# Two gate transfers, and another order of copies, scores, weight splits and last evictions, in a nine-step attention kernel

## The chip, the cores and the metric

The kernel runs on the 8 cores of one Trainium2 chip, each with an eighth of the batch and with no traffic between the cores. A core has five engines with a queue of instructions each: TensorE (matmuls; PE in the profile, PEld for its weight loads), VectorE (DVE), ScalarE (ACT), GpSimd (POOL) and SyncE (SP, which here only issues DMA transfers). They meet through semaphores. The metric is the device time in microseconds of the slowest core, lower is better. TensorE's clock has two levels, 1.2 and 2.4 GHz; the profile gives the granted clock as a share of full speed.

## The reference

64 images of 3 x 96 x 96 become 36 tokens each of width 256. One residual attention follows, with rotary positions, and then a residual layer of eight attention experts, each over all tokens, weighted per token by two of eight gates. In short:

```python
h = patches @ W.T + b                                  # 64 x 36 x 256
h = h + attention(layernorm(h), w_qkv, w_out, b_out)   # 16 heads of 16, rotary
x = layernorm(h)
r = relu(layernorm(x @ rW1.T + rb1) * ln_g + ln_b)
probs = softmax(r @ rW2.T + rb2)                       # 8 experts
gates = top-2 of probs, divided by their sum, zero elsewhere
for e in range(8):
    q, k, v = (heads(x @ w[e].T + bias[e]) for w, bias in (qW,qb), (kW,kb), (vW,vb))
    o = softmax(q @ k.T / 4) @ v
    h = h + gates[e] * (o @ oW[e].T + ob[e])
```

## The kernel before

A core has 8 images, 288 tokens (TOK), held with the features on the partitions in two chunks of 128 (KC). The work goes in nine **steps**: step 0 is the plain attention, steps 1 to 8 are the experts (LAST is 8). A step's attention goes through four **pairs** of images. Each engine has a program of its own, written out by hand; the order of a queue is the order of the code, and semaphore counts join the engines. The names of the functions are alike on all engines, so that `normalize` on VectorE is what TensorE's `subtract_maxima` or `values` waits for or feeds.

The chain of a pair: TensorE multiplies masked keys and queries for bounds on the rows (`maxima`, L454, tile mxb), VectorE reduces them (`reduce_max`, L989, rowmax), GpSimd spreads them along a diagonal (`spread_max`, L1298, maxdiag), TensorE puts their negative into the bank of the scores (`subtract_maxima`, L465, scb) and adds the scores on top (`scores`, L477). ScalarE takes the exponentials (L789, probs), TensorE multiplies them by V and sums them up (`values`, L511 and L499, valb), VectorE divides (`normalize`, L1002 and L1015). In the order before, TensorE's queue has for pair p: subtract maxima of p, maxima of p+1 (at the last pair those of pair 0 of the next step), scores of p, values of p-1, and then a share of other work.

That other work: during step s TensorE projects q, k and v of step s+1 with L333, from hi and lo halves of inputs and weights (`proj`). ScalarE writes the queries (QB, QM, L716 and L718), VectorE masks the keys (`prepare_k`, KM, L980). V is turned by TensorE (`turn_v`, L405) and copied out of PSUM, V of steps 3 and later by VectorE (`copy_v`, L995, four instructions), of steps 0 to 2 by ScalarE (L780). Weights are split by ScalarE (hi) and GpSimd (lo, `split_w`, L1289). Late in step s the output projection of step s-1 runs; VectorE evicts it with bias and gate (`gate_out`, L1038) and GpSimd adds it into h (`add_out`, L1268), in step s+1. The last step's own output is projected, evicted, gated, added and stored in three parts (`project_last_out`, ScalarE's L915 for the first half, VectorE's `finish` and GpSimd's L1341 and L1344). The gates go through a DRAM bounce; `load_gate` broadcasts one expert's gates to all partitions (L253 is the common DMA line of SyncE).

## Time and profile before

| | us |
|---|---|
| median of 3 runs (lowest, highest) | 193.24 (192.66, 195.54) |
| the profiled execution, whole | 192.29 |
| its span on the slowest core, core 4 | 189.7 |
| spans of the eight cores | 184.5 to 189.7 |
| mean granted clock of the eight cores | 0.982 to 0.998 |

The span goes from the first to the last instruction of one core. The rows further down are of core 4 unless a sentence says otherwise. A row of the timeline gives the start, the length, the engine, the line, the operation with its tiles, how many instructions stand together, and in brackets the engine's idle time ahead of it and what ended that; "issue" means that the profile shows nothing that was waited for.

### The profile page before, as it was taken

What the parts mean: (1) busy time and instruction counts of PE and PEld (TensorE: products, weight loads), DVE (VectorE), ACT (ScalarE), POOL (GpSimd) and SP (SyncE); (2) the same over time, 40 slices, a digit from 0 to 9 for tenths busy, and PEclk for the clock granted to TensorE, in tenths of its full rate; (3) what the DMA queues carried; (4) which work ended last, traced back from release to release, by engine and by line L of the source; (5) the groups of instructions that cost most, each with busy time, mean ns of one, the idle gap of its engine ahead of it and who ended that gap; (6) DMA issues with size and microseconds to landing.
All of it is one profiled execution on the core that took longest, in us unless ns stands there. A gap on an engine that the chain in (4) does not pass through costs nothing.

```text
span 189.7 us, 8996 instructions; the slowest of 8 cores (184.5 to 189.7 us)
## 1 busy us (share of the span) xinstructions
PE 169.6 (89%) x3952; PEld 138.2 (73%) x3952; DVE 134.0 (71%) x302; ACT 114.8 (61%) x247; POOL 115.6 (61%) x141
## 2 busy tenths in 40 slices
PE   6779997888989999999998998999999699998980
PEld 6769874567778776777786886778878578876670
DVE  0003776658436687999976789979989747999791
ACT  3013764845796699966777776579677807752220
POOL 8200355820222247758699889999969917954831
PEclk9999999999999999999999999999999969999996
DMA  5839980000000230320312331222321401220002
GB/s 116 239 89 247 282 342 9 5 5 0 3 0 3 66 107 12 106 59 19 100 59 70 59 87 59 59 62 46 99 59 59 90 3 35 65 61 3 3 3 62
DMA packets 7061, 13.54 MB, mean 71 GB/s; under 512 B 1256, under 2 KB 2800, under 8 KB 7024
## 3 DMA queue, kind: packets, MB, share of 16 engines
q1 hardware_dynamic: 6592, 12.09, 22.9%
q10 hardware_dynamic: 432, 0.88, 1.9%
q8 instruction: 31, 0.51, 1.1%
q14 instruction: 6, 0.05, 0.1%
HBM read 12.67 MB, written 0.30 MB: 68 GB/s over the span
## 4 chain that ended last, share of the span: by engine, by line
PE 63%; DVE 13%; ACT 8%; DMA 5%; issue 5%; POOL 3%; ACTq 1%; DVEq 0%; POOLq 0%
PE proj L333 27%; PE scb L477 7%; PE valb L511 5%; DMA xpix<-in_pixels 5%; PE scb L465 4%; PE valb L499 4%; ACT VP L780 4%; PE proj L405 4%; PE mxb L454 3%; DVE KM L980 3%; DVE rsum L1002 3%; DVE rowmax L989 3%; PE valb L333 2%; POOL maxdiag L1298 2%; PE valb L617 1%
## 5 line engine op out<-in xcount | busy, mean ns | idle before, releaser
L1298 POOL TENSOR_TENSOR maxdiag<-rowmax,ct 128x288 bf16<-128x288 f32 x72 | 48.1, 689 | 45.7 <-DVE rowmax L989 45.2
L1002 DVE RECIPROCAL rsum<-valb 128x144 f32<-128x144 f32 x35 | 36.8, 1050 | 4.5 <-PE valb L499 4.3
L789 ACT ACTIVATE probs<-scb 128x576 f32<-128x576 f32 x36 | 23.5, 654 | 26.7 <-PE scb L477 26.6
L989 DVE TENSOR_REDUCE rowmax<-mxb 128x8 f32<-128x288 f32 x72 | 29.5, 452 | 14.3 <-PE mxb L454 14.0
L333 PE MATMUL proj<-x_hi,w_hi 128*128 128x288 f32 x84 | 27.5, 327 | 0.9 <-ACT VP L780 0.5
L1289 POOL TENSOR_TENSOR w_lo<-wx,w_hi 128x512 fp32r<-128x512 f32 x21 | 26.5, 1278 | 0.6 <-ACT w_hi L760 0.5
L477 PE MATMUL scb<-QM,kf 32*36 32x72 f32 x1152 | 24.7, 222 | 0.3 <-issue 0.3
L333 PE MATMUL proj<-x_lo,w_hi 128*128 128x288 f32 x84 | 24.8, 295 | 0.0
L333 PE MATMUL proj<-x_hi,w_lo 128*128 128x288 f32 x84 | 24.6, 293 | 0.0
L980 DVE TENSOR_SCALAR KM<-kf,ct 128x288 bf16<-128x288 f32 x32 | 19.5, 651 | 4.6 <-ACT kf L727 3.8
L780 ACT ACTIVATE VP<-proj 36x256 f32<-36x256 f32 x48 | 19.1, 398 | 4.0 <-PE proj L405 3.4
L477 PEld LDWEIGHTS scb<-QM,kf 32*36 32x36 f32 x1152 | 19.2, 108 | 1.5 <-issue 1.1
L333 PEld LDWEIGHTS proj<-x_hi,w_hi 128*128 128x128 f32 x84 | 15.7, 187 | 5.8 <-issue 3.6
L465 PE MATMUL scb<-maxdiag,same_slot 128*128 128x288 bf16 x72 | 16.5, 296 | 3.3 <-POOL maxdiag L1298 2.4
L499 PE MATMUL valb<-probs,ct 128*32 128x144 f32 x280 | 16.7, 294 | 1.7 <-issue 1.7
L511 PE MATMUL valb<-probs,VP 128*32 128x36 f32 x1152 | 16.8, 201 | 0.3 <-DVE rvar L1125 0.3
L718 ACT ACTIVATE QM<-proj,qbm,ct 128x288 f32<-128x288 f32 (+1 forms) x32 | 16.6, 575 | 0.0
L511 PEld LDWEIGHTS valb<-probs,VP 128*32 128x32 f32 x1152 | 12.8, 111 | 4.2 <-ACT probs L789 1.1
L333 PEld LDWEIGHTS proj<-x_lo,w_hi 128*128 128x128 f32 x84 | 15.8, 188 | 0.1
L333 PEld LDWEIGHTS proj<-x_hi,w_lo 128*128 128x128 f32 x84 | 15.8, 188 | 0.0
L454 PEld LDWEIGHTS mxb<-KM,QB 32*64 32x64 bf16 x576 | 7.7, 104 | 9.3 <-issue 8.5
L454 PE MATMUL mxb<-KM,QB 32*64 32x72 bf16 x576 | 11.6, 197 | 1.9 <-issue 1.9
(167 smaller groups left out, 315.0 us busy)
## 6 DMA issues: line engine op xcount, KB each, us to landing
wx<-in_wqkv SPq DMA_DIRECT2D x15, 256.0 KB, 2.7
wx<-in_wqkv SPq DMA_DIRECT2D x3, 768.0 KB, 12.3
wo<-in_wout SPq DMA_DIRECT2D x8, 256.0 KB, 2.8
gate_all<-gate_dram SPq DMA_DIRECT2D x8, 144.0 KB, 3.8
w<-in_w_attn SPq DMA_DIRECT2D x2, 512.0 KB, 7.1
xpix<-in_pixels ACTq DMA_DIRECT2D x1, 432.0 KB, 9.9
tokw<-in_tok_W SPq DMA_DIRECT2D x1, 384.0 KB, 8.2
ct<-in_table SPq DMA_DIRECT2D x1, 375.0 KB, 10.0
```

Source lines behind the costliest of these rows:

```text
L333: last = mm(o, lhsT, rhs, start=(k == 0), stop=(k == len(pairs) - 1))
L454: last = mm(pair_columns(mxb[slot(j), c, 0:NH * T])[:, g, i], QB[at, s % 2, g, n], KM[at, s % 2, g, :, image(n)], start=True, stop=True)
L465: mm(scb[:, c, 0:NH * T], same_slot[:], maxdiag[:, k % 2, c].rearrange("p h t -> p (h t)"), start=True, stop=False)
L477: last = mm(pair_columns(scb[positions(j), c, 0:NH * T])[:, g, i], kf[at, s % 2, g, image(n)], QM[at, s % 2, g, :, image(n)], start=False, ...
L499: last = mm(o[tile(x, g), HT:2 * HT].rearrange("p (c i t) -> p c i t", c=KC, i=2), const("ones_slot"), probs[:, k % 2].rearrange("k c (g x ...
L511: last = mm(o[tile(x, g), image(2 * c + i)], VP[:, s % 2, 2 * p + i, g * HH + 2 * c + x].rearrange("k d j -> k (d j)"), probs[:, k % 2, c, ...
L780: last = act_f(dst, src, ACT.Copy)
L980: last = v.tensor_scalar(KM[:, s % 2, chunks, x, tokens], kf[:, s % 2, chunks, tokens], xmask[:, x:x + 1], None, ALU.mult)
L989: v.tensor_reduce(rowmax[:, k % 2, c], mxb[:, c, 0:NH * T].rearrange("p (h t) -> p h t", t=T), AX, ALU.max)\
L1002: v.reciprocal(rsum[:, k % 2], (bank[2] if at_end else valb[k % 2])[:, HT:2 * HT]).then_inc(S["rsum_ready"], 1)
L1289: g_.tensor_tensor(w_lo[:, t], wx[:, (s - 1) % WQ, t], w_hi[:, t], ALU.subtract).then_inc(S["w_lo_ready"], 1)
L1298: g_.tensor_tensor(maxdiag[:, k % 2, c], rowmax[:, k % 2, c].unsqueeze(2).to_broadcast([P, NH, T]), const("negdiag").unsqueeze(1).to_broad ...
```

## The change

- **Gates.** The six transfers of the gates of experts 2 to 7 (counted from 0) become two of three rows each: rows 2 to 4 after exponentials 17, rows 5 to 7 after exponentials 27 (`load_gates`). The gates share semaphores accordingly.
- **Step 0.** On TensorE the values of pair 0 and of pair 1 both come in pair 1's place; VectorE normalizes pair 0 ahead of the reduction of pair 3; ScalarE copies the second half of V in two pieces behind the exponentials of pairs 1 and 2, and splits step 2's weights (`split_w(2, ·)`) behind the table load for the square root and not between the exponentials.
- **Step 1.** ScalarE copies the first half of V whole, ahead of the first exponentials.
- **Steps 3 and 4** (`KEYS_LATE`). The maxima of the next step's pair 0 come behind the scores of pair 3 and the turning of V on TensorE, and VectorE makes its four copies of V ahead of reducing them.
- **Step 8.** The maxima of the next pair come ahead of the subtraction. The outputs of steps 6 and 7 are evicted with their bias by ScalarE (`hold_out`) into a part of xpix, and GpSimd multiplies by the gates and adds (`add_held`), for step 6 ahead of spreading the maxima of pair 2; VectorE's `gate_out` is gone there. The last output's parts get PSUM banks 0, 1 and 3 and `project_last_out(2)` waits for no eviction.

```diff
@@ SyncE
+            def load_gates(lo, hi, exps=0):
...
+                load(gate_all[:, lo:hi], gate_dram[lo:hi].partition_broadcast(P), gate_loaded[lo])
...
-            load_gate(2, 17)
+            load_gates(2, 5, 17)
...
-            load_gate(3, 22)
...
-            load_gate(4, 27)
+            load_gates(5, 8, 27)
             load_out(6, 28)
-            load_gate(5, 29)
             load_out(7, 30)
-            load_gate(6, 31)
-            load_gate(7, 32)
@@ TensorE, attend
-                    if (s, p) != (0, PAIRS // 2):
+                    ahead = s == LAST or (s, p) == (0, PAIRS // 2)
+                    if not ahead:
                         subtract_maxima(s, p)
                     if p + 1 < PAIRS and not late_maxima:
                         maxima(s, p + 1)
-                    elif 1 <= s < LAST and p + 1 == PAIRS:
+                    elif 1 <= s < LAST and p + 1 == PAIRS and s not in KEYS_LATE:
                         maxima(s + 1, 0)
...
+                    if ahead:
                         subtract_maxima(s, p)
                     scores(s, p)
                     for f in early.get(p, ()):
                         f()
+                    if p + 1 == PAIRS and s in KEYS_LATE:
+                        maxima(s + 1, 0)
...
-                    if p:
+                    if (s, p) == (0, 1):
+                        values(0, 0)
+                        values(0, 1)
+                    elif p and (s, p) != (0, 2):
                         values(s, p - 1)
@@ TensorE, end
-            project_last_out(2, ("half_kept", 1))
+            project_last_out(2)
@@ ScalarE
+            def hold_out(s, g):
...
+                act.wait_ge(S["out_done"], s * UNITS + g + 1)
+                act_f(held[:, s - LAST + 2, g], proj[g][:, 0:TOK], ACT.Identity, bias=obias[:, s - 1, g:g + 1], scale=1.0)\
+                    .then_inc(S["out_read"], 1)
...
-            attend(0, {0: [lambda: keep_vt(0, 1)], 1: [lambda: copy_v(0, 1), lambda: split_w(2, 0)],
-                       2: [lambda: split_w(2, 1)], 3: [lambda: split_w(2, 2)]})
+            attend(0, {0: [lambda: keep_vt(0, 1)], 1: [lambda: copy_v(0, 1, (0,))], 2: [lambda: copy_v(0, 1, (1,))]})
             load_table(ACT.Sqrt)
+            split_w(2, 0)
+            split_w(2, 1)
             square(1, 0)
             root(1, 0)
+            split_w(2, 2)
...
-            copy_v(1, 0, (0,))
+            copy_v(1, 0)
             attend(1, {
-                0: [lambda: copy_v(1, 0, (1,)), lambda: keep_q(1, 1), lambda: keep_k(1, 1), router_bias,
+                0: [lambda: keep_q(1, 1), lambda: keep_k(1, 1), router_bias,
...
+            hold_out(LAST - 2, 0)
+            hold_out(LAST - 2, 1)
+            attend(LAST, {1: [lambda: hold_out(LAST - 1, 0)], 2: [lambda: hold_out(LAST - 1, 1)]})
@@ VectorE
-                    elif s < LAST:
+                    elif s < LAST and s not in KEYS_LATE:
                         reduce_max(s + 1, 0)
...
                         work[p] += [lambda: copy_v(s + 1, 0), lambda: copy_v(s + 1, 1)]
+                        if s in KEYS_LATE:
+                            work[p].append(lambda: reduce_max(s + 1, 0))
...
             reduce_max(0, 2)
+            normalize(0, 0)
             reduce_max(0, 3)
-            normalize(0, 0)
@@ GpSimd
+            def add_held(s):
+                b = held[:, s - LAST + 2]
+                pool.wait_ge(gate_loaded[s - 1], 16)
+                for g in range(KC):
+                    pool.wait_ge(S["out_read"], (s - 1) * UNITS + g + 1)
+                    g_.tensor_tensor(b[:, g], b[:, g], gate_all[:, s - 1], ALU.mult).then_inc(S["held_gated"], 1)
+                    pool.wait_ge(S["held_gated"], (s - LAST + 2) * UNITS + g + 1)
+                    pool.wait_ge(S["out_added"], (s - 1) * UNITS + g + 1)
+                    g_.tensor_tensor(h[:, g], b[:, g], h[:, g], ALU.add).then_inc(S["out_added"], 1)
...
-                    if s > 3 and p == (3 if s == 4 else 1):
+                    if 3 < s < LAST and p == (3 if s == 4 else 1):
                         add_out(s - 2)
+                    if s == LAST and p == 0:
+                        add_held(s - 2)
...
-            add_out(LAST - 1)
...
+            add_held(LAST - 1)
```

On VectorE at the boundary of steps 4 and 5 the queue had, with the reduction (rowmax) of step 5's first maxima ahead of the copies of V (VP):

```order
L980 TENSOR_SCALAR KM<-kf,ct 128x288 x2
L1002 RECIPROCAL rsum<-valb 128x144
L1015 TENSOR_TENSOR OT<-valb,rsum 128x2x72
L989 TENSOR_REDUCE rowmax<-mxb 128x8 x2
L995 COPY VP<-proj 36x2x128 x4
L1002 RECIPROCAL rsum<-valb 128x144
```

and there now stands in VectorE's queue, at the same place:

```order
L997 TENSOR_SCALAR KM<-kf,ct 128x288 x2
L1019 RECIPROCAL rsum<-valb 128x144
L1032 TENSOR_TENSOR OT<-valb,rsum 128x2x72
L1012 COPY VP<-proj 36x2x128 x4
L1006 TENSOR_REDUCE rowmax<-mxb 128x8 x2
L1019 RECIPROCAL rsum<-valb 128x144
```

The four copies have moved ahead of the reduction. On TensorE at the same boundary, before, with scb the bank of the scores and the L405 matmuls the turning of V:

```order
L465 MATMUL scb<-maxdiag,same_slot 128x288 x2
L454 MATMUL mxb<-KM,QB 64x2x36 x16
L477 MATMUL scb<-QM,kf 36x2x36 x16
L405 MATMUL proj<-ct,VT 100x128 x8
L511 MATMUL valb<-probs,VP 32x36 x16
L499 MATMUL valb<-probs,ct 32x144 x4
```

and on TensorE at the same place now:

```order
L466 MATMUL scb<-maxdiag,same_slot 128x288 x2
L478 MATMUL scb<-QM,kf 36x2x36 x16
L406 MATMUL proj<-ct,VT 100x128 x8
L455 MATMUL mxb<-KM,QB 64x2x36 x16
L512 MATMUL valb<-probs,VP 32x36 x16
L500 MATMUL valb<-probs,ct 32x144 x4
```

The maxima have moved behind the scores and the turning of V. On GpSimd in step 8, before, from the last split of attention outputs (o_lo) to the last output's multiplication by its gates:

```order
L1283 TENSOR_TENSOR o_lo<-OT,o_hi 128x576
L1298 TENSOR_TENSOR maxdiag<-rowmax,ct 128x288 x6
L1268 TENSOR_TENSOR h<-gated,h 128x288 x2
L1298 TENSOR_TENSOR maxdiag<-rowmax,ct 128x288 x2
L1268 TENSOR_TENSOR h<-gated,h 128x288 x2
L1341 TENSOR_TENSOR gated<-gated,gate_all 128x2x144
```

and on GpSimd in step 8 now, where xpix is the place that ScalarE evicts to:

```order
L1307 TENSOR_TENSOR o_lo<-OT,o_hi 128x576
L1322 TENSOR_TENSOR maxdiag<-rowmax,ct 128x288 x4
L1296 TENSOR_TENSOR xpix<-xpix,gate_all 128x288
L1299 TENSOR_TENSOR h<-xpix,h 128x288
L1296 TENSOR_TENSOR xpix<-xpix,gate_all 128x288
L1299 TENSOR_TENSOR h<-xpix,h 128x288
L1322 TENSOR_TENSOR maxdiag<-rowmax,ct 128x288 x4
L1296 TENSOR_TENSOR xpix<-xpix,gate_all 128x288
L1299 TENSOR_TENSOR h<-xpix,h 128x288
L1296 TENSOR_TENSOR xpix<-xpix,gate_all 128x288
L1299 TENSOR_TENSOR h<-xpix,h 128x288
L1367 TENSOR_TENSOR xpix<-xpix,gate_all 128x2x144
```

The first pair of additions has gone from behind the maxima of pair 2 to ahead of them, and has a multiplication with each addition.

## Rows read from the trace of the kernel before

**Rows 1.** The page's first part: busy us (share of the span) xinstructions, core 4.
```profile
PE 169.6 (89%) x3952; PEld 138.2 (73%) x3952; DVE 134.0 (71%) x302; ACT 114.8 (61%) x247; POOL 115.6 (61%) x141
```

**Rows 2.** The cores, the two that the text compares: span and mean granted clock.
```profile
core 4: 189.7 us, clock 0.982
core 5: 187.4 us, clock 0.995
```

**Rows 3.** Timeline, ScalarE and VectorE: start us, us, instruction [idle before <-releaser].
```profile
39.82 0.44 ACT L701 ACTIVATE sq<-xn 128x288 f32<-128x288 f32 x1 [0.45 <-DVE xn L936]
...
71.72 1.21 DVE L1136 SCALAR_TENSOR_TENSOR std<-std,rvar 72x4 f32<-72x4 f32 x1
```

**Rows 4.** Timeline, ScalarE and TensorE, start of step 1.
```profile
54.98 0.85 ACT L718 ACTIVATE QM<-proj,qbm,ct 128x144 f32<-128x144 f32 x2
...
55.88 0.40 PE L333 MATMUL proj<-x_hi,w_hi 128*128 128x288 f32 x1
```

**Rows 5.** Timeline, TensorE, end of step 3.
```profile
101.16 0.32 PE L454 MATMUL mxb<-KM,QB 32*64 32x72 bf16 x16 [0.71 <-issue]
```

**Rows 6.** Timeline, VectorE, ends of steps 3 and 4.
```profile
102.60 1.78 DVE L995 COPY VP<-proj 36x256 f32<-36x256 f32 x4
...
118.31 0.81 DVE L989 TENSOR_REDUCE rowmax<-mxb 128x8 f32<-128x288 f32 x2
```

**Rows 7.** Timeline, GpSimd, steps 4 and 5.
```profile
106.73 1.30 POOL L1298 TENSOR_TENSOR maxdiag<-rowmax,ct 128x288 bf16<-128x288 f32 x2 [0.56 <-DVE rowmax L989]
...
119.06 1.29 POOL L1298 TENSOR_TENSOR maxdiag<-rowmax,ct 128x288 bf16<-128x288 f32 x2
120.31 1.57 POOL L1268 TENSOR_TENSOR h<-gated,h 128x288 f32<-128x288 f32 x2
121.84 2.51 POOL L1289 TENSOR_TENSOR w_lo<-wx,w_hi 128x512 fp32r<-128x512 f32 x2
124.31 1.31 POOL L1298 TENSOR_TENSOR maxdiag<-rowmax,ct 128x288 bf16<-128x288 f32 x2
```

**Rows 8.** Timeline, TensorE, scores of step 4, then projection and scores in step 5.
```profile
105.83 0.67 PE L477 MATMUL scb<-QM,kf 32*36 32x72 f32 x32
...
123.66 0.40 PE L333 MATMUL proj<-x_hi,w_hi 128*128 128x288 f32 x1
...
126.05 0.67 PE L477 MATMUL scb<-QM,kf 32*36 32x72 f32 x32
```

**Rows 9.** Timeline, TensorE, step 8: scores of pairs 1 and 2, last projection.
```profile
173.60 0.67 PE L477 MATMUL scb<-QM,kf 32*36 32x72 f32 x32
...
176.48 0.67 PE L477 MATMUL scb<-QM,kf 32*36 32x72 f32 x32
...
184.04 1.11 PE L333 MATMUL proj<-OT,wo 128*128 128x72 f32 x8 [0.45 <-ACT gated L915]
```

**Rows 10.** Timeline, VectorE and GpSimd, step 8.
```profile
171.25 0.82 DVE L989 TENSOR_REDUCE rowmax<-mxb 128x8 f32<-128x288 f32 x2 [0.32 <-PE mxb L454]
...
171.86 1.30 POOL L1298 TENSOR_TENSOR maxdiag<-rowmax,ct 128x288 bf16<-128x288 f32 x2 [3.22 <-DVE rowmax L989]
...
174.74 1.30 POOL L1298 TENSOR_TENSOR maxdiag<-rowmax,ct 128x288 bf16<-128x288 f32 x2 [1.59 <-DVE rowmax L989]
```

**Rows 11.** TensorE of core 4, then core 5; core 4's window, queues, gate transfers.
```profile
152.00 0.31 PE L499 MATMUL valb<-probs,ct 128*32 128x144 f32 x1 [1.66 <-issue]
...
151.15 0.31 PE L499 MATMUL valb<-probs,ct 128*32 128x144 f32 x1 [1.36 <-issue]
...
152.00:155.40 3.40, 3.40 (x14) 3.09 (x15) 1.88 (x3) 0.00 (x0) 0.64 (x1) 0.55 0.02 5
...
q8 instruction: 1, 0.02, 4.2%
...
146.41 0.33 SPq L253 DMA_DIRECT2D gate_all<-gate_dram  x1
...
gate_all<-gate_dram SPq DMA_DIRECT2D x8, 144.0 KB, 3.8
```

More of the change, by code:

```diff
@@ L192, in build @@
         wx_loaded = [ctx.enter_context(nc.semaphore(f"wx_loaded{e}")) for e in range(NE)]
-        gate_loaded = [ctx.enter_context(nc.semaphore(f"gate_loaded{e}")) for e in range(NE)]
+        first, second, middle, late = (ctx.enter_context(nc.semaphore(f"gates_loaded{k}")) for k in range(4))
+        gate_loaded = [first, second] + [middle] * 3 + [late] * 3
         wo_loaded = [ctx.enter_context(nc.semaphore(f"wo_loaded{e}")) for e in range(NE)]
@@ L248, in build @@
         OUT_BANKS = (0, 6)
+        LAST_BANKS = (0, 1, 3)
+        KEYS_LATE = (3, 4)
         @block.sync
@@ L344, in mean @@
                 else:
-                    wait(("out_added", u + 1))
+                    wait(("out_added", u + 1), v_free(0, 1))
                 product(bank[NORM_BANKS[n, u][0]][:, 0:HALF], [(mean_d[:], h[:, c, half(u)]) for c in range(KC)]).then_inc(S["mean_done"], 1)
@@ L434, in project_last_out @@
                 for m in range(KC):
-                    last = product(proj[k % 2][:, m * n:(m + 1) * n],
+                    last = product(bank[LAST_BANKS[k]][:, m * n:(m + 1) * n],
                                    [(wo[:, (LAST - 1) % WO, c, chunk(m)], OT[:, LAST % 2, c, LAST_PARTS[k]]) for c in range(KC)])
@@ L904, in _ @@
             })
-            for s in range(2, STEPS):
+            for s in range(2, LAST):
                 if s == 3:
@@ L910, in _ @@
                 attend(s, work_of(s))
-            act.wait_ge(S["out_added"], LAST * UNITS)
+            hold_out(LAST - 2, 0)
+            hold_out(LAST - 2, 1)
+            attend(LAST, {1: [lambda: hold_out(LAST - 1, 0)], 2: [lambda: hold_out(LAST - 1, 1)]})
             act.wait_ge(S["out_done"], LAST * UNITS + 1)
             for m in range(KC):
-                last = act_f(gated[:, m, half(0)], proj[0][:, m * HALF:(m + 1) * HALF], ACT.Identity,
+                last = act_f(held[:, 2, m, half(0)], proj[0][:, m * HALF:(m + 1) * HALF], ACT.Identity,
                              bias=obias[:, LAST - 1, m:m + 1], scale=1.0)
@@ L1052, in finish @@
                     dve.wait_ge(gate_loaded[LAST - 1], 16)
-                    dve.wait_ge(S["out_added"], LAST * UNITS)
+                    dve.wait_ge(S["out_added"], (LAST - 2) * UNITS)
                 part, n = LAST_PARTS[k], LAST_PARTS[k].stop - LAST_PARTS[k].start
                 for m in range(KC):
-                    last = v.scalar_tensor_tensor(out=gated[:, m, part], in0=proj[k % 2][:, m * n:(m + 1) * n],
+                    last = v.scalar_tensor_tensor(out=gated[:, m, part], in0=bank[LAST_BANKS[k]][:, m * n:(m + 1) * n],
                                                   scalar=obias[:, LAST - 1, m:m + 1], in1=gate_all[:, LAST - 1, part], op0=ALU.add, op1=ALU.mult)
@@ L1074, in attend @@
                         gate_second()
-                    if p == 0 and s == LAST:
-                        gate_out(s - 2, 0)
-                        gate_out(s - 2, 1)
                     for f in work.get(p, ()):
@@ L1086, in work_of @@
                     work[0] += [router_probs, router_top]
-                if s == LAST:
-                    work[2].append(lambda: gate_out(s - 1, 0))
                 work[0].append(lambda: normalize(s - 1, PAIRS - 1))
@@ L1098, in work_of @@
                         work[p] += [lambda: copy_v(s + 1, 0), lambda: copy_v(s + 1, 1)]
+                        if s in KEYS_LATE:
+                            work[p].append(lambda: reduce_max(s + 1, 0))
                     work[p].append(lambda p=p: normalize(s, p - 1))
-                if s == LAST:
-                    work[3].append(lambda: gate_out(s - 1, 1))
                 if s == 2:
@@ L1335, in _ @@
                         split_w(s + 2, 1)
-            add_out(LAST - 1)
-            first = gated[:, :, half(0)]
+            add_held(LAST - 1)
+            first = held[:, 2, :, half(0)]
             pool.wait_ge(gate_loaded[LAST - 1], 16)
```

12 lines of the change are left out of this document (6 added, 6 removed).

## The prediction

> **What bounds the kernel now.** I read the page's table of busy times first. TensorE is busy for 89% of the span [rows 1], so outside the start and the end a saving has to come out of time in which TensorE waits, and a loss is any new wait of TensorE. Then the cores: the slowest sets the time, and it is core 4 with 189.7 us at the lowest clock of all [rows 2]. The profiled execution took 192.29 us, so 2.6 us lie around the span. Then TensorE's instructions in order of time, to find its waits, and beside each wait the queues of VectorE and GpSimd, because the order of the scores runs through all of them: TensorE multiplies for the row maxima (L454), VectorE reduces them (L989), GpSimd spreads them (L1298), TensorE subtracts them (L465) and only then makes the scores (L477). The reader is to see one regularity that the whole sum uses. GpSimd starts at 124.31, 171.86 and 174.74, and the scores follow at 126.05, 173.60 and 176.48: 1.74 us each time [rows 7 to 10]. There GpSimd's start sets TensorE's, and whatever delays GpSimd by a microsecond delays TensorE by one. GpSimd is busy for only 61% of the span, but from 119.06 to 124.31 its rows follow each other without a pause: 1.29, 1.57 and 2.51 us, then the next maxima [rows 7].
>
> **Gates 2 to 7 in two transfers.** Six DMAs of 144 KB become two of 432 KB. The second is issued where the one of the fifth expert was, at 146.41 [rows 11], and its first gates are read behind GpSimd's maxima at 171.86 [rows 10]; the first is issued behind the first exponentials of step 4 and read in step 5. The hiding work is a step of attention and more, so I cost it at nothing. What it costs if that cover is gone stands under the rivals: a fetch of instructions that has to get past the transfer.
>
> **Step 0.** Values of pair 1 come ahead of the turning of V, and the copies of V are halved around the exponentials. Following the four engines through it, the exponentials of pair 2 come about 0.3 us earlier, but VectorE now reduces the maxima of pair 3 behind a normalization, and the scores of pair 3 start where they did. The three splits of weights move behind the table load: two of them now stand in ScalarE's queue ahead of the square that began at 39.82 [rows 3], where they replace one split and a load that ran in that order before, so the square is some 0.1 us later. GpSimd's part of the splits then runs beside VectorE's small operations of the normalization. Such a neighbour can be dear: an operation of four columns took 1.21 us beside a split [rows 3]. Only one of the operations falls so. I take +0.2 us, with ends of -0.3 and +1.2, nearer to the low end because GpSimd's pass is two thirds over when that operation starts. The Trainium skill (SBUF — State Buffer, Who interferes with whom) says that VectorE with two inputs in SBUF and GpSimd reading SBUF shut each other out for a whole instruction; the 1.21 us agree, and by that rule alone the term would be up to one GpSimd pass, 1.3 us.
>
> **Step 1.** All four copies of V go ahead of the first exponentials. TensorE's projection behind them no longer waits. But its next projection (L333 at 55.88) needs ScalarE's masked queries, which end at 54.98 + 0.85 = 55.83 [rows 4]; those stand behind the same five instructions in either order, so their end doesn't move. 0 us, between -0.1 and +0.1.
>
> **Steps 3 and 4: the keys' maxima behind the scores.** TensorE waited 0.71 us for the masked keys of the next step [rows 5], in step 4 as long as in step 3, and those waits go. What is late next? VectorE now makes its four copies of V, 1.78 us [rows 6], ahead of reducing these maxima, and GpSimd's whole queue stands behind that.
>
> In step 3 the scores, and the turning of V behind them, come 0.85 us earlier (the wait and the matmuls of the maxima themselves), so the copies start near 101.75 instead of 102.60, end near 103.5, and the reduction starts there. GpSimd follows 0.6 us after a reduction's start (171.25 and 171.86 [rows 10]), at 104.15; plus 1.74 the scores of step 4 stand at 105.9, against 105.83 before [rows 8]. The 0.71 us are given back at once. Behind its 1.30 us GpSimd has two splits, 2.51 us; they now end at 107.95, so the maxima that it took at 106.73 after a pause of 0.56 us [rows 7] come 1.2 us later, and TensorE, which had some slack there, gets its scores about 0.35 us later.
>
> In step 4 VectorE is free at 118.31 [rows 6] in both orders. Before, it reduced there; now it copies for 1.78 us and reduces at 120.1, or 120.5 with the lateness from step 3. GpSimd starts at 121.1 and not at 119.06, and runs through 1.29 + 1.57 + 2.51 us to reach the next maxima at 126.5 and not at 124.31 [rows 7]. Two things wait for that on TensorE. The projection for step 6, at 123.66 before, needs the first split, which now ends at 125.3; and the scores at 126.05 become 126.5 + 1.74 = 128.2 [rows 8]. Steps 5 to 7 are as before and TensorE is full in them, so nothing gives this back. I take +2.1 us for both steps. The low end is -0.4: the two waits gone, 1.4, and GpSimd late by one only. The high end is +2.8, GpSimd late in full and one further pass.
>
> **Step 8.** Four things change. Maxima go ahead of the subtraction: VectorE waited 0.32 us for them [rows 10], reduces 0.3 earlier, and the 0.16 us of these matmuls no longer stand between subtraction and scores, so the scores of pair 1 move from 173.60 to 173.15: -0.45. ScalarE takes over the evictions of the outputs of steps 6 and 7; four instructions on an engine that is busy for 61% [rows 1], behind exponentials and not ahead of them, so free. GpSimd now multiplies by the gates as well as adds, and does so for step 6 *ahead* of the maxima of pair 2, where before it added behind them. That is a new wait: four passes, 1.57 us for two of them [rows 7], and a little for each wait on its own product, 3.3 us in all. Starting at 171.57 + 1.30 = 172.87 they end at 176.15, and only then come the maxima that began at 174.74. The scores of pair 2 are at 176.15 + 1.74 - 0.16 = 177.7 against 176.48 [rows 9]: +1.25 with the 0.45 already in it. At the very end the last projection loses its wait of 0.45 us for ScalarE [rows 9], and VectorE one eviction ahead of it: -0.5. Together +0.75, between -0.9 (GpSimd isn't late) and +1.3.
>
> **The sum.** 0 + 0.2 + 0 + 2.1 + 0.75 = +3.05 us: 192.29 becomes 195.3. The profiled execution is the lowest of the four times known, 0.95 us under the median of the three runs; on that median the sum gives 196.3. I predict 195.8, between the two, which is 1.3% above the median before.
>
> **Rivals.** (a) *The delay of GpSimd is absorbed.* If the reduction in step 4 gets in earlier than I schedule it, or the passes run shorter, both steps cost nothing, and step 8 costs half: -0.2 to +0.8 us, some 193.4. For it: the 1.7 us pause-free reserve that TensorE shows nowhere else; against it: the row at 121.84 leaves 0.5 us of slack ahead of 123.66.
>
> (b) *Faster: the waits go and nothing takes their place.* The place is the boundary of step 4 and 5. If GpSimd reaches the first split by about 122.4, 0.5 us later than before, TensorE keeps both 0.7 us, and with step 8 at its low end of -0.9 the kernel gains 2.3: 190.9. It decides where VectorE finds room for its copies ahead of 118.3. Against it: VectorE's rows there follow each other without a pause.
>
> (c) *Slower by more: TensorE runs out of instructions.* On core 4 it stood 1.66 us at 152.00 with nothing to wait for, and on core 5 1.36 us at the same instruction [rows 11]. The instruction queue moved its block between 149.6 and 151, behind a gate transfer issued at 146.41, and such a transfer lands 3.8 us after its issue [rows 11]. After core 4's pause the clock stood at 0.55 for 3.4 us, on average, so near 1.2 GHz; core 5's pause left it at full, mean 0.995 [rows 2, 11]. The transfer ahead of that block is now three times as large. If it takes as long as before, the term is 0; if all of the 3.8 us went with the bytes, the block would come up to 7.6 us later. I take 0.6 more, as the queues around there are all but idle (2% in the stretch behind it), and a clock that falls once more, in this pause or in those that steps 4 and 5 now get, 1.5 us: +3.05 + 2.1 gives 197.4 to 198.9 from the two bases. The Trainium skill (Runtime: NRT & Kernel Launch, Instruction fetch mechanics) calls a block's fetch mostly hidden; by that the pause of 1.66 us would not be there, and core 4 would end some 3 us sooner. The rows of cores 4 and 5 speak against it here. The Trainium skill (DMA: Bandwidth & Descriptors, Queues, rings and completion order) has an engine drain a whole packet of one ring before it turns to the next, which fits a block that comes behind the gates.
>
> **How the numbers follow.** Forecast 0.48, (a) 0.18, (b) 0.10, (c) 0.24. A measurement of this kernel tells about 2%, 3.9 us, from no change. Faster by that, under 189.4, only the far end of (b): 0.03. Slower by that, over 197.1: most of (c), 0.20, and the upper fifth of the forecast, 0.10: 0.30. The rest is 0.67. The range leaves out most of (b) below and the end of (c) above: 191.8 to 198.8.
>
> **What would show it.** In the profile after, TensorE's waits ahead of the maxima at the end of steps 3 and 4 are gone, and it waits instead at the subtraction that opens steps 4 and 5 and, after pair 0 of step 5, for the split weights. GpSimd's first spread of step 5 stands about 2 us later against TensorE's projections of step 4. In step 8 GpSimd's rows read spread, four passes, spread, and the scores of pair 2 come 4.5 us after those of pair 1, not 2.9. The evictions by ScalarE delay no exponential. I am wrong if the reduction of step 5's first maxima isn't preceded by VectorE's copies in time, if GpSimd has finished its four passes before TensorE comes to pair 2, or if the slowest core is set by a pause for instructions that comes or goes.

## The result, and the profile after

The changed kernel took 195.1 us, median of 5 runs (193.64 to 195.56), against 192.9 us (192.41 to 195.54) for the kernel before: a ratio of 1.0105, 95% interval 1.0055 to 1.0156. Ratios, here and below, leave out slow executions (one half of the chip slower than the other at a lower clock, or a time over 1.5% above the kernel's fastest). The profiled execution took 194.59 us, with a span of 192.7 us on its slowest core, which is now core 7.

The page and the cores of the kernel after, to be read beside [rows 1, 2]:

```profile
PE 170.8 (89%) x3952; PEld 138.4 (72%) x3952; DVE 132.0 (68%) x298; ACT 116.6 (61%) x251; POOL 118.7 (62%) x145
...
core 4: 188.7 us, clock 0.998
...
core 7: 192.7 us, clock 0.991
```

Busy shares hardly move. What moved is seen when the timeline is cut at rows that both kernels have: the scores (L477 before, L478 after). Their first matmul starts, in us from the core's first instruction, on the slowest core of each kernel:

| scores of step, pair | before, core 4 | after, core 7 | stretch before | after | difference |
|---|---|---|---|---|---|
| 0, 0 | 28.04 | 27.99 | | | -0.05 |
| 1, 1 | 57.92 | 58.96 | 29.88 | 30.97 | +1.09 |
| 3, 0 | 88.86 | 89.87 | 30.94 | 30.91 | -0.03 |
| 5, 1 | 126.05 | 129.05 | 37.19 | 39.18 | +1.99 |
| 6, 3 | 148.00 | 151.01 | 21.95 | 21.96 | +0.01 |
| 7, 3 | 166.45 | 169.83 | 18.45 | 18.82 | +0.37 |
| 8, 3 | 179.17 | 183.78 | 12.72 | 13.95 | +1.23 |
| end of the span | 189.74 | 192.70 | 10.57 | 8.92 | -1.65 |

The differences add up to the 2.96 us between the spans. Three stretches agree within 0.5 us on all eight cores of these two kernels: 3,0 to 5,1 (call it **M**; median 37.20 before, 39.18 after), 7,3 to 8,3 (**L**; 12.73 and 13.96) and from there to the end (**T**; 10.58 and 8.92). Two scatter more and are told as ranges: 0,0 to 1,1 (**S**) and 6,3 to 7,3 (**G**).

M first. VectorE, GpSimd and TensorE of the kernel after at the boundary of steps 4 and 5, core 7 (the timeline, to [rows 6 to 8]):

```profile
119.68 1.77 DVE L1012 COPY VP<-proj 36x256 f32<-36x256 f32 x4
121.48 0.82 DVE L1006 TENSOR_REDUCE rowmax<-mxb 128x8 f32<-128x288 f32 x2
...
122.08 1.30 POOL L1322 TENSOR_TENSOR maxdiag<-rowmax,ct 128x288 bf16<-128x288 f32 x2 [1.71 <-DVE rowmax L1006]
123.34 1.55 POOL L1282 TENSOR_TENSOR h<-gated,h 128x288 f32<-128x288 f32 x2
124.84 2.51 POOL L1313 TENSOR_TENSOR w_lo<-wx,w_hi 128x512 fp32r<-128x512 f32 x2
127.31 1.30 POOL L1322 TENSOR_TENSOR maxdiag<-rowmax,ct 128x288 bf16<-128x288 f32 x2
...
122.90 0.28 PE L466 MATMUL scb<-maxdiag,same_slot 128*128 128x288 bf16 x1 [0.34 <-POOL maxdiag L1322]
126.26 0.37 PE L334 MATMUL proj<-x_hi,w_hi 128*128 128x288 f32 x1 [1.09 <-POOL w_lo L1313]
129.05 0.67 PE L478 MATMUL scb<-QM,kf 32*36 32x72 f32 x32
```

GpSimd, which ran through without a pause before, now stands 1.71 us for VectorE's reduction, and hands that on: 0.34 us of TensorE at the subtraction and 1.09 us at the projection that needs the split weights. The scores again follow GpSimd by 1.74 us (127.31 and 129.05). In step 3 the waits of [rows 5] are gone and given back: the scores of step 4 stand 16.99 us behind those of step 3 in both kernels (88.86 to 105.83 in [rows 8], 89.87 to 106.86 after).

Step 8 of the kernel after, GpSimd and TensorE, core 7 (to [rows 9, 10]):

```profile
176.23 0.79 POOL L1296 TENSOR_TENSOR xpix<-xpix,gate_all 128x288 f32<-128x288 f32 x1
177.10 0.80 POOL L1299 TENSOR_TENSOR h<-xpix,h 128x288 f32<-128x288 f32 x1
177.86 0.79 POOL L1296 TENSOR_TENSOR xpix<-xpix,gate_all 128x288 f32<-128x288 f32 x1
178.73 0.79 POOL L1299 TENSOR_TENSOR h<-xpix,h 128x288 f32<-128x288 f32 x1
179.48 2.54 POOL L1322 TENSOR_TENSOR maxdiag<-rowmax,ct 128x288 bf16<-128x288 f32 x4
...
176.55 0.71 PE L478 MATMUL scb<-QM,kf 32*36 32x72 f32 x32
...
180.29 0.28 PE L466 MATMUL scb<-maxdiag,same_slot 128*128 128x288 bf16 x1 [0.93 <-POOL maxdiag L1322]
...
181.05 0.71 PE L478 MATMUL scb<-QM,kf 32*36 32x72 f32 x32
```

The four passes stand ahead of the maxima of pair 2, and its scores come 4.50 us behind those of pair 1, against 2.88 in [rows 9].

The end, GpSimd, ScalarE and SyncE, of the kernel before (core 4) and after (core 7):

```profile
182.50 0.80 POOL L1268 TENSOR_TENSOR h<-gated,h 128x288 f32<-128x288 f32 x1 [2.94 <-DVE gated L1038]
184.13 0.79 POOL L1341 TENSOR_TENSOR gated<-gated,gate_all 128x288 f32<-128x288 f32 x1 [0.83 <-ACT gated L915]
185.00 0.79 POOL L1344 TENSOR_TENSOR h<-gated,h 128x288 f32<-128x288 f32 x1
...
183.33 0.65 ACT L915 ACTIVATE gated<-proj,ct 128x144 f32<-128x144 f32 x2 [2.73 <-POOL h L1268]
...
185.81 1.97 SPq L253 DMA_DIRECT2D out_h<-h  x3
```

```profile
185.10 0.79 POOL L1299 TENSOR_TENSOR h<-xpix,h 128x288 f32<-128x288 f32 x1
187.18 0.80 POOL L1367 TENSOR_TENSOR xpix<-xpix,gate_all 128x288 f32<-128x288 f32 x1 [1.29 <-ACT xpix L932]
188.05 0.79 POOL L1370 TENSOR_TENSOR h<-xpix,h 128x288 f32<-128x288 f32 x1
...
186.38 0.65 ACT L932 ACTIVATE xpix<-proj,ct 128x144 f32<-128x144 f32 x2 [1.18 <-PE proj L334]
...
188.87 1.92 SPq L258 DMA_DIRECT2D out_h<-h  x3
```

The three stores of the output stand in one queue, and the first waits for GpSimd's addition of the first half. From there to the end it is 3.9 us before and 3.8 after; what became shorter lies ahead, from the last scores to the first store: 6.64 us (179.17 to 185.81) before, 5.09 (183.78 to 188.87) after. Before, ScalarE's half of the last output stood for GpSimd's addition, and that for VectorE's last eviction; after, it stands for its projection alone.

The two scattered stretches, TensorE of core 7 after, and its window behind the second pause (to [rows 11]):

```profile
33.28 0.19 PE L512 MATMUL valb<-probs,VP 128*32 128x36 f32 x1 [0.96 <-issue]
...
155.28 0.69 PE L500 MATMUL valb<-probs,ct 128*32 128x144 f32 x2 [1.93 <-issue]
...
155.30:158.70 3.40, 3.40 (x13) 2.96 (x14) 1.88 (x3) 0.00 (x0) 0.35 (x1) 0.50 0.03 7
```

The second is the pause of rival (c), on another core than before: it is there on cores 2, 4, 6 and 7, 1.31 to 1.93 us (0.83 to 1.66 on four cores before), and on the slowest core it is again followed by 3.4 us at the lower clock. The first is new: cores 0, 3, 5, 6 and 7 stand 0.35 to 0.96 us at the last matmul of pair 1's values in step 0. No core did that before. TensorE's instructions come in blocks, each one packet on the instruction queue (q8). On these five cores the packet of such a block ended at 30.9 to 32.2 us, and TensorE came to that place in its queue 0.2 to 0.8 us later; in the kernel before it came to the same place 1.8 us or more behind the packet.

### The profile page after: what moved, and what is told of

It is laid out like the page before. It is cut to its first block, busy times and chain, and to the rows that moved or that the text cites. A ratio compares the mean times of both kernels' runs of the same rounds, so it can differ in the third digit from the quotient of the medians.

```text
span 192.7 us, 8999 instructions; the slowest of 8 cores (188.6 to 192.7 us)
## 1 busy us (share of the span) xinstructions
PE 170.8 (89%) x3952; PEld 138.4 (72%) x3952; DVE 132.0 (68%) x298; ACT 116.6 (61%) x251; POOL 118.7 (62%) x145
## 4 chain that ended last, share of the span: by engine, by line
PE 52%; DVE 19%; ACT 8%; POOL 7%; issue 6%; DMA 5%; ACTq 0%; POOLq 0%; DVEq 0%
PE proj L334 21%; PE scb L478 6%; DMA xpix<-in_pixels 5%; PE valb L512 5%; DVE rsum L1019 4%; PE scb L466 4%; PE valb L500 3%; DVE KM L997 3%; POOL maxdiag L1322 3%; ACT VP L787 3%; PE proj L406 3%; DVE VP L1012 3%; PE mxb L455 3%; DVE rowmax L1006 3%; PE mxb L334 2%
## 5 line engine op out<-in xcount | busy, mean ns | idle before, releaser
L478 PE MATMUL scb<-QM,kf 32*36 32x72 f32 x1152 | 24.5, 222 | 0.0
L478 PEld LDWEIGHTS scb<-QM,kf 32*36 32x36 f32 x1152 | 19.1, 108 | 2.0 <-issue 1.2
L723 ACT ACTIVATE QB<-proj,ct 128x288 bf16<-128x288 f32 (+1 forms) x16 | 7.8, 486 | 10.5 <-PE proj L334 10.5
L767 ACT ACTIVATE w_hi<-wx 128x512 fp32r<-128x512 f32 x21 | 13.1, 632 | 0.1
```

The lines of the kernel that those rows point to most:

```text
L478: last = mm(pair_columns(scb[positions(j), c, 0:NH * T])[:, g, i], kf[at, s % 2, g, image(n)], QM[at, s % 2, g, :, image(n)], start=False, ...
```

## The experiments

S is given for the cores whose clock stayed at full in it (near 30 us it falls to 1.2 GHz for 3.4 us on some cores of most kernels, the one before included, and S is then 30.9 to 31.3). M, L and T are medians over the cores, G the smallest and the largest. The kernel before ran beside each group of kernels again; where a kernel ran once, its time is given, and in brackets that of the kernel before beside it.

| kernel | time, ratio to before (95%) | S | M | G | L | T |
|---|---|---|---|---|---|---|
| before | 1 | 29.85-29.88 | 37.20 | 14.97-18.45 | 12.73 | 10.58 |
| after | 1.0105 (1.0055-1.0156) | 29.85-30.97 | 39.18 | 14.97-18.81 | 13.96 | 8.92 |
| keys_back | 0.9993 (0.9925-1.0062) | 29.84-30.86 | 37.22 | 14.97-17.50 | 13.96 | 8.92 |
| keys_pe | 0.9945 (0.9884-1.0005) | 29.84-30.89 | 37.97 | 14.97-17.57 | 13.96 | 8.92 |
| out6_back | 1.0010 (0.9945-1.0074) | 29.85-30.93 | 39.24 | 14.97-19.05 | 12.54 | 9.21 |
| held_behind | 190.64 us, one run (192.36, median of 11) | 29.85-30.88 | 39.20 | 14.97-14.99 | 14.11 | 8.92 |
| out67_back | 194.57 us, one run (190.84, one run) | 29.85-31.00 | 39.20 | 14.97-19.05 | 12.54 | 9.60 |
| step0_back | 1.0129 (1.0035-1.0224) | 29.71-29.76 | 39.20 | 14.97-20.41 | 13.96 | 8.92 |
| shift128 | 202.47 us, one run (190.84, one run) | 29.84-29.85 | 39.18 | 14.97-16.74 | 13.96 | 8.93 |
| undone3 | 0.9881 (0.9804-0.9958) | 29.73-29.75 | 37.21 | 14.97-18.84 | 12.54 | 9.21 |
| undone3_g6 | 0.9893 (0.9842-0.9943) | 29.73-29.75 | 37.21 | 14.97-18.69 | 12.54 | 9.24 |
| undone3_g22 | 0.9827 (0.9775-0.9879) | 29.73-29.77 | 37.21 | 14.97-16.35 | 12.55 | 9.22 |
| undone3_g22_wo | 0.9858 (0.9806-0.9910) | 29.72-29.77 | 37.21 | 14.97-16.07 | 12.54 | 9.21 |
| gates_only | 0.9942 (0.9876-1.0008) | 29.85-29.87 | 37.20 | 14.97-18.62 | 12.72 | 10.57 |

**keys_back.** Undoes the ends of steps 3 and 4.

```diff
-        KEYS_LATE = (3, 4)
+        KEYS_LATE = ()
```

> The changed kernel with KEYS_LATE empty, so that the ends of steps 3 and 4 are as before and all else is as changed. I measure the stretch from the scores that open step 3 to the scores of pair 1 in step 5, median of the cores: 37.20 us before, 39.18 after. Theory (VectorE's copies ahead of the reduction hold up GpSimd's queue): the stretch goes back to 37.2, and the kernel to about 193.1, 2.0 under the changed one. Rival (the 2 us come from elsewhere, such as the longer gate transfer that is issued in step 4): the stretch stays near 39.2 and the time near 195.

M is 37.22: the whole 2.0 us belong to this part, and the rival falls, since the longer gate transfer was still there.

**keys_pe.** Keeps the late order on TensorE and gives VectorE its old one.

```diff
-                    elif s < LAST and s not in KEYS_LATE:
+                    elif s < LAST:
                         reduce_max(s + 1, 0)
...
-                        if s in KEYS_LATE:
-                            work[p].append(lambda: reduce_max(s + 1, 0))
```

> The changed kernel, but VectorE reduces the maxima of the next step's first pair ahead of its four copies of V, as before, while TensorE keeps the late order. Theory (the order on TensorE gains its two waits, the order on VectorE loses them and more): TensorE's waits of 0.7 us stay away, GpSimd isn't late, and the stretch from step 3's first scores to pair 1 of step 5 becomes 35.4 to 35.8 us, against 37.20 before and 39.18 after; the kernel about 191.7. Rival 1 (late maxima on TensorE are themselves what delays the reduction): the stretch is 38 or more. Rival 2 (TensorE has no slack to win, the scores wait for GpSimd at the same time in either order): 37.2.

M is 37.97: 1.2 less than after, so VectorE's order makes most of the loss, but 0.8 more than before, so the waits that TensorE is spared are not won. That is 0.03 under rival 1's bound. VectorE of this kernel in step 3 and TensorE in steps 3 and 4, core 4:

```profile
101.12 0.85 DVE L1006 TENSOR_REDUCE rowmax<-mxb 128x8 f32<-128x288 f32 x2 [2.42 <-PE mxb L455]
...
102.92 0.53 PE L334 MATMUL proj<-o_hi,wo_hi 128*128 128x288 f32 x2 [0.62 <-DVE VP L1012]
...
119.65 0.53 PE L334 MATMUL proj<-o_hi,wo_hi 128*128 128x288 f32 x2 [1.22 <-DVE VP L1012]
```

The wait has moved to the output projection, which needs the bank that VectorE's copies free. In step 3 those copies stand behind a reduction that waits for TensorE's late maxima, as rival 1 had it: the scores of step 4 come 0.74 us later than before, which is nearly the whole loss. In step 4 the wait only changes its place. My theory for this kernel falls.

**out6_back, held_behind, out67_back.** Step 8. The first gives step 6's output back to VectorE's eviction, with GpSimd's additions behind the maxima of pair 2; the second only moves GpSimd's four passes there; the third gives step 7's output back too.

```diff
# out6_back, GpSimd and ScalarE (out67_back also gives up hold_out and add_held of LAST - 1)
-                    if s == LAST and p == 0:
-                        add_held(s - 2)
-                    if 3 < s < LAST and p == (3 if s == 4 else 1):
+                    if s > 3 and p == (3 if s == 4 else 1):
                         add_out(s - 2)
-            hold_out(LAST - 2, 0)
-            hold_out(LAST - 2, 1)
# held_behind, GpSimd
-                    if s == LAST and p == 0:
+                    if s == LAST and p == 1:
                         add_held(s - 2)
```

> The changed kernel, but the output of step 6 goes as before: VectorE evicts it with gate and bias, GpSimd adds it behind the maxima of pair 2 of step 8; the output of step 7 stays with ScalarE and GpSimd. Stretches, median of the cores: from the last scores of step 7 to the last of step 8, 12.73 us before and 13.96 after; from there to the end of the core, 10.58 before and 8.92 after. Theory (four passes of GpSimd ahead of the maxima of pair 2 cost the time): the first becomes 12.2 to 12.4 (before, less 0.45 for the maxima ahead of the subtraction), the tail stays at 8.9, the kernel is about 1.6 under the changed one, 193.5. Rival (the extra 1.2 us come with the new order of maxima and subtraction): the first stays near 13.9. Second rival (the shorter tail came from VectorE's relief in step 8): the tail goes back to 10.6.

L is 12.54 and T 9.21: 1.4 us less in L and 0.3 more in T than after, L 0.14 above the theory's range; both rivals fall. ScalarE's evictions, which also go away here, are not the cause: in the changed kernel ScalarE is idle for 0.4 us or more ahead of each exponential of step 8 (core 7). The new order of maxima and subtraction is worth 0.19 us by the last scores (12.73 to 12.54): those of pair 1 come 0.43 us earlier, and half of it is lost by pair 2.

> The changed kernel, with GpSimd's four passes for the output of step 6 behind the maxima of pair 2 of step 8 and not ahead of them. The scores of pairs 1, 2 and 3 of step 8 stand in the changed kernel 3.7, 8.2 and 11.0 us or so behind those of the last pair of step 7 less its share; what counts is the difference from pair 1 to pair 2, 4.5 us there and 2.9 before, and from pair 2 to pair 3, 2.6 in the kernel before. Theory (a queue that is late passes its lateness on to whoever stands behind it): pair 2 comes 1.6 earlier again, but the same passes now stand ahead of the maxima of pair 3, which come about 1.5 to 1.8 later; the stretch from the last scores of step 7 to the last of step 8 stays at 13.6 to 14.2 us. Rival (pair 3 has slack for it): 12.4.

L is 14.11: as the theory has it. Pair 2 comes as in out6_back (5.11 us behind pair 0), and pair 3 pays. GpSimd and TensorE of this kernel, core 0:

```profile
174.99 0.80 POOL L1296 TENSOR_TENSOR xpix<-xpix,gate_all 128x288 f32<-128x288 f32 x1
...
178.24 1.29 POOL L1322 TENSOR_TENSOR maxdiag<-rowmax,ct 128x288 bf16<-128x288 f32 x2
...
179.05 0.28 PE L466 MATMUL scb<-maxdiag,same_slot 128*128 128x288 bf16 x1 [0.98 <-POOL maxdiag L1322]
```

The 3.3 us of passes are too long for either gap. Whether they stand ahead of pair 2 or of pair 3 changes L by 0.15 us; that GpSimd has four passes there, and not two, costs 1.4.

> The changed kernel with the outputs of both step 6 and step 7 evicted with their gates by VectorE and added by GpSimd as before; the banks of the last output and its first half's own place for ScalarE stay as changed. The tail from the last scores to the end of the core: 10.58 us before, 8.92 after, 9.21 with step 6's output alone as before. Theory (the end hangs on GpSimd's addition of step 7's second part, which waits for the last eviction in VectorE's queue, and behind it on the last half's gates, addition and store): the tail becomes 10.0 to 10.6. Rival (the banks and the separate place, by which the last halves no longer wait for each other, made the gain): it stays near 9.2.

T is 9.60, between the theory's 10.0 and the rival's 9.2, so each has a part: of the 1.66 us that the tail lost, 0.98 stay with VectorE evicting as before. What stays changed is that ScalarE's half has a place of its own, and so doesn't wait for GpSimd's addition as in L915 before, and that the last parts have banks of their own; no run tells these two apart. ScalarE's eviction of step 7 brings 0.39 more (9.60 to 9.21) and that of step 6 another 0.29.

**step0_back, shift128.** The first gives step 0 its old orders (TensorE, VectorE, ScalarE, and without the wait for ScalarE's copies of V's second half that TensorE got ahead of the next layernorm's means); the second leaves the order and puts 128 more instructions near the start of TensorE's queue.

```diff
# step0_back, TensorE
-                    if (s, p) == (0, 1):
-                        values(0, 0)
-                        values(0, 1)
-                    elif p and (s, p) != (0, 2):
+                    if p:
                         values(s, p - 1)
# shift128, TensorE; two waits make one instruction
             keep_warm(bank[7], 5)
+            for _ in range(256):
+                wait(("consts_ready", 1))
```

> The changed kernel with the orders of step 0 as before on TensorE, VectorE and ScalarE. The stretch from the first scores to those of pair 1 of step 1 is 29.87 us before and 30.90 after, median of the cores. In the changed kernel TensorE stands 0.35 to 0.96 us at the last matmul of pair 1's values on cores 0, 3, 5, 6 and 7 with nothing to wait for, and the clock is at half for 3.4 us from near 30 on cores 1 and 2. Theory (the moved values bring TensorE to the next block of instructions before it is there): the stretch goes back to 29.9 on most cores, with no such pause, 1.0 less. Rival (the splits behind the table load or the normalization ahead of the reduction cost the time): the stretch is also 29.9, but the difference lies behind the scores of pair 3; compare where it arises, in the changed kernel 1.06 between the scores of pairs 1 and 2. Second rival (the clock fell by chance in these runs): the stretch stays above 30.5 on some cores.

S is 29.71 to 29.76 on the seven cores with a full clock, and the pause is gone. In time the kernel doesn't show it: 1.0129, with pauses near 155 of up to 2.46 us on its slowest cores. The first rival has a small part: on core 4 of the changed kernel, which does not pause, the new order costs 0.16 us between the scores of pairs 1 and 2, gains 0.27 by pair 3 and loses 0.22 behind it, 0.11 in all. The second rival holds in part: on one core the clock still fell.

> The changed kernel with 128 more instructions in TensorE's queue, waits that are already met, put where TensorE waits for its inputs at the start anyway. Nothing else moves; every later instruction stands 128 places further on, half a block of the 256 that a 16 KB transfer of instructions holds. Theory (TensorE stops at the end of a block whose successor isn't there yet): the pause at the last matmul of pair 1's values in step 0, 0.35 to 0.96 us on five cores, is gone at that place, the stretch from the first scores to pair 1 of step 1 becomes 29.8 to 29.9 on cores with a full clock, and the pauses at one matmul each near 79 and 154 leave those matmuls too. Rival (something at those places holds TensorE that the profile doesn't name, such as the values' data): the pauses stay at the same matmuls, and the stretch at 30.4 to 31.0.

The pauses at the three matmuls are gone on all cores. TensorE of this kernel at that place, core 3, and its first wait, core 0:

```profile
41.61 0.47 PE L500 MATMUL valb<-probs,ct 128*32 128x144 f32 x8
42.04 0.47 PE L512 MATMUL valb<-probs,VP 128*32 128x36 f32 x32
42.32 0.47 PE L500 MATMUL valb<-probs,ct 128*32 128x144 f32 x8
```

```profile
15.16 1.30 PE L626 MATMUL proj<-xpix,tokw 128*128 128x144 f32 x4 [11.33 <-issue]
```

The 32 matmuls run through. On six other cores the clock fell in this stretch, so only two show S itself, 29.84 and 29.85. That the added waits cost nothing was wrong: the first scores came 10 us later. A pause that leaves its matmul when the program is shifted isn't made by that matmul or its data.

Where the pauses stand can be counted in the traces. TensorE's queue has 8057 recorded instructions in the changed kernel: 7904 matmuls and weight loads and 153 waits and drains. In their order the pauses near 33, 79, 104, 114 and 155 us stand at places 699, 2492, 3771, 4284 and 6332, and shift128's few at 6587, 7099 and 7612: all a multiple of 256 apart, to within one. The pages count 31 transfers of instructions for the changed kernel and 32 for shift128. The packets of the instruction queue also tell when a pause ends. Of all 14 kernels, on all cores, every idle time of TensorE from 25 us on that is 0.3 us or longer and put to "issue", but for those ahead of maxima as in [rows 5], stands at such a place, 153 of them; and each ends 1.2 to 1.7 us after the end of the last packet with a block of instructions. So TensorE stands for the next block. Why a packet is late on some cores and not on others stays open.

**undone3 and its three versions.** The changed kernel with keys_back, out6_back and step0_back together; then with the gates sent otherwise.

```diff
# undone3_g22, SyncE
+            load_gates(5, 8, 22)
             load_piece(7, 0, 23)
...
-            load_gates(5, 8, 27)
# undone3_g22_wo, in addition
             load_out(5, 26)
+            load_out(6, 26)
-            load_out(6, 28)
# undone3_g6: load_gates(e, e + 1) at 17, 22, 27, 29, 31, 32 for e = 2 to 7
```

> The changed kernel with three of its parts as before: step 0's orders, the ends of steps 3 and 4, and step 6's output. The two gate transfers stay. From the three runs that undid one each: 1.1 less in the stretch from the first scores to pair 1 of step 1, 2.0 less between step 3 and pair 1 of step 5, 1.1 less from the last scores of step 7 to the end. Theory (the parts are independent and add up): 195.1 - 4.2 = 190.9 us, some 1.2% under the kernel before. Rival (the slowest core is set by pauses for instructions near 80 and 154, and these fill what is gained): 192 to 193, no faster than before.

190.52 us, as the sum had it: 1.2% under the kernel before.

> As the kernel with the three parts as before, but the second gate transfer is issued behind exponentials 22 and not 27, some 20 us earlier. In the runs so far TensorE stood 0.8 to 2.5 us at the last values of step 6, near 151 to 156, on two to five cores of each run, and there the instruction block had come behind a gate transfer. Theory (the block is late because it queues behind that transfer): no core pauses there, the stretch from the last scores of step 6 to the last of step 7 is 14.97 us on all cores (15.0 to 20.4 so far), and the slowest core gains 1.5 to 3 us: 188.5 to 189.5. Rival 1 (the block is late by itself, since the instructions there are many and short): the pauses stay, 191. Rival 2 (the transfer takes its pause along): a new pause of like size near 130.

188.71 us, ratio 0.9827: the fastest kernel here, faster than the kernel before and the changed one; its interval overlaps that of undone3. The longest G is 16.35, but pauses of 0.38 to 1.09 us stay on four cores, so the theory holds in part; no core pauses near 130, so the second rival falls. The slowest core of the profile, core 7, stood 2.04 us at another block's end, at 105.35 us. In held_behind, with the transfer where the change put it, no core paused either; one profile of a kernel doesn't settle it.

> As the kernel with three parts as before and the second gate transfer behind exponentials 22, and also step 7's output weights are loaded directly behind those of step 6 (exponentials 26, near 137 us) and not behind 28 (near 145 to 149). Between 143 and 156 us no data moves then but blocks of instructions. With the gates alone moved, pauses of 0.4 to 1.1 us were left at the last values of step 6 on four cores. Theory (the block is late behind whatever transfer is under way): no pause there on any core, 14.97 us from the last scores of step 6 to the last of step 7 on all eight, and 188.0 to 188.7 us. Rival (these pauses come from the instructions' own density, and the transfers only add to it): 0.4 to 1.1 us stay on some cores, 188.7.

The theory falls: 0.83 us on three cores, and 189.35 us, no better than undone3_g22 (the intervals overlap). TensorE of this kernel, core 0, and its queues from 148.5 to 152.4 us:

```profile
152.39 0.31 PE L500 MATMUL valb<-probs,ct 128*32 128x144 f32 x1 [0.83 <-issue]
...
DMA packets 1, 0.02 MB, mean 4 GB/s; under 512 B 0, under 2 KB 0, under 8 KB 0
...
q8 instruction: 1, 0.02, 2.0%
```

The edit did not clear the queues as far as was expected: two weight transfers were issued from 143.66 us on, not near 137, and moved data until 147.4. Then no packet moved until the block's own, which went from 149.8 to 151.0 us, and TensorE stood until 152.39. In those 2.3 us no transfer held the block back; whether the ones ahead of them did, or the density of the instructions, as the rival says, isn't shown.

> As the kernel with the three parts as before, but with six gate transfers of one row each, as before. If a three times larger transfer holds a block of instructions longer, the pauses near 152 are shorter here, 0.8 to 1.7 us as in the kernel before against 1.3 to 2.5 in the kernels with two transfers, and the time is some 0.5 us lower than with two transfers. If size doesn't matter, both agree within 0.3%.

189.82 against 190.52 us, ratios 0.9893 and 0.9881: no difference that shows, and pauses of 0.65 to 1.93 us on five cores.

**gates_only.** The kernel before with load_gates(2, 5, 17) and load_gates(5, 8, 27) in place of the six.

> The kernel before with nothing changed but the gates of experts 2 to 7 in two transfers. Theory of the prediction (0 us, hidden): the same as before within 0.5%, with pauses at the last values of step 6 on some four cores as before. Rival (a transfer three times as large holds the block longer): the pauses there are 1.3 to 2.5 us in place of 0.8 to 1.7, and the kernel is 0.3 to 1% slower.

0.9942 (0.9876 to 1.0008): no loss, and M, L and T are those of the kernel before. Its profile has pauses at the last values of step 6 on two cores, of 1.09 and 1.91 us; whether they are longer than before stays open.

## Why the prediction was right, and where it was not

The forecast was 195.8 us and +3.05 us in the profiled execution; it was 195.1 and +2.3, the spans +2.96. The sum is right partly by luck: the end gained 1.15 us more than forecast, and pauses in S and G took 0.9 and 0.4 us that the sum doesn't have. And one of the prediction's own signs of being wrong came in part: core 7 is the slowest for its two pauses.

- **Gates, 0 us.** Borne out by gates_only and by undone3 against undone3_g6.
- **Steps 3 and 4, +2.1 us.** +1.98 (M's medians), by the steps named: the waits of step 3 given back at once, GpSimd late behind VectorE's copies, TensorE waiting at the subtraction and for the split weights. keys_back takes all of it away. Rivals (a) and (b), which needed room in VectorE's queue, fall; keys_pe shows that even VectorE's old order leaves none.
- **Step 8 ahead of the end, +1.25 us.** L rose by 1.23, with the 4.5 us between pairs 1 and 2. Two of its parts are smaller than forecast and offset each other: by out6_back GpSimd's passes cost 1.42 us and not 1.7, and the new order of the maxima leaves 0.19 and not 0.45.
- **The end, -0.5 us.** It gave 1.65. The step that failed is "the last projection loses its wait of 0.45 us for ScalarE [rows 9], and VectorE one eviction ahead of it": I followed TensorE to its last matmul. The span ends with a queue of three stores, and the first hangs on GpSimd, which hung on VectorE's last eviction and ScalarE's half behind it. So step 8 with the end came out at -0.4 and not +0.75.
- **Step 0, +0.2 us.** It is 0.1 (29.85 against 29.74 us in step0_back) on cores without a pause, and up to 1.2 (30.97) with one. The step that failed is "the scores of pair 3 start where they did": TensorE, made to run without waits through the values of pairs 0 and 1, came to the end of an instruction block before the next was there, and the scores of pair 3 come 8.27 to 8.88 us behind those of pair 0, against 7.87 before. I had the pause as a rival, but looked for it only where a transfer grew. In the six kernels with the new order and unshifted instructions, 21 of 34 cores with a full clock show it; of 41 in the seven with the old order, none.
- **Step 1, 0 us.** It is -0.13, just outside the -0.1 to +0.1 given: step0_back differs from the kernel before in S by step 1's copies alone, and its S is 29.74 against 29.87; the gain stands between the scores of 1,0 and 1,1 (6.63 to 6.50). From 1,1 to 3,0 the slowest cores differ by -0.03.
- **Rival (c).** Near 152 the pause and the fall of the clock came back about as large as before on the slowest core (+0.37), so its 0.6 and 1.5 us were not needed there. A pause for instructions did come, in step 0, where no transfer had changed. That the transfer's size matters isn't shown. The Trainium skill (Runtime: NRT & Kernel Launch, Instruction fetch mechanics) has instructions fetched in blocks of 16 KiB or 256 instructions, which the places of the pauses agree with, and the profile's 31 transfers of 0.51 MB in all, 16.5 KB each. It calls the crossing from one block to the next mostly hidden; that agrees with most of a core's 31, and not with the row at 152.39 above, where a block with no other packet under way left 0.83 us uncovered.

## What to carry to other kernels

When an instruction is moved ahead, write down what its engine has queued behind it and follow that queue to the next engine: here 0.7 us won on TensorE twice cost 2 us through VectorE and GpSimd, and only the order of all three told it. At the end of a kernel start from the last store and walk back, not from the last matmul. And compare kernels by stretches between rows that both have: the medians of M, L and T over eight cores agreed to 0.06 us between kernels with the same part where the time itself scattered by 2%.

## What the runs showed of the hardware

- TensorE can stand at the end of an instruction block, 0.3 to 2.5 us in these kernels: at places a multiple of 256 instructions apart, until 1.2 to 1.7 us after the next block's packet has ended. It goes away or moves when 128 instructions are put ahead. The clock fell to 1.2 GHz for 3.4 us or more with some of the longer pauses (1.93 us on core 7 after, 2.46 in step0_back), and not with others (2.20 in keys_pe).
- A wait that is already met is not free on TensorE: with 128 such instructions ahead of it the first projection of core 0 stood 11.33 us in shift128 and 0.45 in the changed kernel, an estimated 85 ns for each.
